# A two-layer cross-attention kernel whose inputs are handed over transposed and packed, with a reordered prologue

## The edit

The arrays are laid out otherwise before they are handed to the kernel: x and the output by partition, context, layer 0's weights, feed-forward and router weights and the experts transposed, the mask both as it is and transposed, and biases and weights packed into a few arrays, so that one transfer brings several. On the chip the transposes of context, masks, weights and experts go, with their copies out of PSUM. The context stays in SBUF for both layers. The transposed mask is scaled by GpSimd, into three buffers. The rows of -1 in the stacks come by DMA from a constant tile instead of from memsets. In the prologue only batches 0 and 1 are normalized and transposed ahead of the first scores; batches 2 to 7 are normalized by GpSimd and transposed between the scores of the filling pass. Ternary feed-forward weights are made partly by ScalarE and partly by GpSimd, during the batches of layer 0. The hardware loop over the middle batches of layer 0 is unrolled.

```diff
...
-            for b in range(-1, 2):
+            for b in range(-1, NB + 1):
                 body(b, b % 2)
                 if b in between:
                     between[b]()
-            with eng.Fori(1, NB // 2 - 1) as t:
-                body(t * 2, 0)
-                body(t * 2 + 1, 1)
-            for b in range(NB - 2, NB + 1):
-                body(b, b % 2)
...
+        def pre_apply(eng, part, applied):
+            for n in PRE_TILES[part]:
+                last = eng.tensor_scalar(xn_all[:, n, :], x_res[:, n, :], ln_mv[:, n, 0:1], ln_rstd[:, n:n + 1],
+                                         ALU.subtract, ALU.mult)
...
+            eng.dma_start(mask_in[:, :, :, :], inp["mask"][:, b, :, :, :]).then_inc(a.k_in, DMA)
+        def minus_load(eng, r):
+            for j in range(HPS):
+                rows_j = slice(j * HR, j * HR + 2)
+                eng.dma_start(k_blocks[r][rows_j, :, j, :].bitcast(F32),
+                              minus[rows_j, None, :].to_broadcast([2, SETS, S])).then_inc(minus_loaded[r], DMA)
...
-                    eng.wait_ge(att[0].cT_ps, NB)
-                    context_load(eng, a, 0)
                     mask_load(eng, a, 0)
                     eng.wait_ge(a.k_q, 1)
+                    eng.wait_ge(a.k_k, 1)
                     mask_load(eng, a, 1)
-                    eng.wait_ge(a.cT_ps, 1)
-                    context_load(eng, a, 1)
-                elif two_ahead(l, b) and after(b, -1):
-                    eng.wait_ge(a.cT_ps, b + 2)
-                    context_load(eng, a, b + 2)
-                    if l == 1:
-                        eng.wait_ge(a.k_q, b + 2)
-                        mask_load(eng, a, b + 2)
+                elif l == 1 and two_ahead(l, b) and after(b, -1):
+                    eng.wait_ge(a.k_q, b + 2)
+                    eng.wait_ge(a.k_k, b + 2)
+                    mask_load(eng, a, b + 2)
...
             a = att[0]
             x_load(0)
-            context_load(eng, a, 0)
-            column(bq[0], "L0_xattn_bq", qk_bias_loaded)
-            column(bk[0], "L0_xattn_bk", qk_bias_loaded)
+            eng.dma_start(b_all[:, :], inp["b"]).then_inc(bias_loaded, DMA)
             x_load(1)
-            eng.dma_start(ffn_raw[:, 0, :, :], inp["L0_ffn_w1"].rearrange("(c p) d -> p c d", p=P)).then_inc(ffn_loaded, DMA)
-            eng.dma_start(ffn_raw[:, 1, :, :], inp["L0_ffn_w2"].rearrange("d (c p) -> d c p", p=P)).then_inc(ffn_loaded, DMA)
-            eng.dma_start(conv_w[:, :, :], inp["L0_ffn_conv_w"].rearrange("(c p) o k -> p (c o) k", p=P)).then_inc(ffn_loaded, DMA)
-            eng.wait_ge(a.cT_ps, 1)
-            context_load(eng, a, 1)
             eng.wait_ge(const_ready, 2)
             for r in range(2):
                 eng.dma_start(q_dram[r][:, 0:DH, :], zeros[:, :]).then_inc(zero_stored, DMA)
-            for l in range(2):
-                column(bv[l], f"L{l}_xattn_bv", bias_loaded)
-                eng.dma_start(bo[l][:, :], inp[f"L{l}_xattn_bo"].partition_broadcast(P)).then_inc(bias_loaded, DMA)
-            column(bq[1], "L1_xattn_bq", bias_loaded)
-            column(bk[1], "L1_xattn_bk", bias_loaded)
+            x_load(2)
+            eng.dma_start(w_all[:, 2:4, :], inp["w"][:, 2:4, :]).then_inc(wvo_loaded, DMA)
+            eng.wait_ge(const_ready, 3)
+            eng.wait_ge(stack_zeroed[0], 2)
+            minus_load(eng, 0)
+            eng.dma_start(w_all[:, 4:8, :], inp["w"][:, 4:8, :]).then_inc(w1_loaded, DMA)
+            eng.dma_start(bo_all[:, :, :].rearrange("p l d -> p (l d)"),
+                          inp["bo"].partition_broadcast(P)).then_inc(bo_loaded, DMA)
+            eng.dma_start(ffn_w[:, :, :], inp["ffn_w"]).then_inc(ffn_loaded, DMA)
             eng.wait_ge(a.qk_lo, 1)
             parts_store(eng, a, 0)
-            for n, dst in enumerate((w_raw[:, 4, :], wk[1][:, :], wv[1][:, :], wo[1][:, :])):
-                eng.dma_start(dst, inp[f"L1_xattn_W{'qkvo'[n]}"]).then_inc(w1_loaded, DMA)
+            eng.wait_ge(zero_stored, 2 * DMA)
             hold(eng, a.to_dram, 2 * DMA)
-            eng.wait_ge(zero_stored, 2 * DMA)
-            eng.wait_ge(stack_zeroed[0], 1)
-            stack_loads(eng, a, 0, 0, 0)
+            for half in range(2):
+                stack_loads(eng, a, 0, 0, half)
+            eng.wait_ge(stack_zeroed[1], 2)
+            minus_load(eng, 1)
             eng.wait_ge(a.qk_lo, 2)
             parts_store(eng, a, 1)
-            eng.wait_ge(stack_zeroed[1], 1)
-            stack_loads(eng, a, 0, 0, 1)
+            eng.dma_start(ctxT[:, 2:NB, :], inp["ctxT"][:, 2:NB, :]).then_inc(ctx_loaded[1], DMA)
             hold(eng, a.to_dram, 4 * DMA)
-            eng.wait_ge(stack_zeroed[1], 2)
             eng.wait_ge(a.stack[0], 5 * DMA)
             stack_loads(eng, a, 1, 1, 0)
-            eng.dma_start(conv_b[:, :], inp["L0_ffn_conv_b"].rearrange("(c p) -> p c", p=P),
-                          allow_slow_non_contiguous=True).then_inc(ffn_loaded, DMA)
-            eng.dma_start(router_raw[:, :], inp["L1_ffn_router_w"]).then_inc(ffn_loaded, DMA)
+            eng.dma_start(conv[:, :, :], inp["conv"]).then_inc(conv_loaded, DMA)
+            eng.dma_start(conv_rows[:, :, :].rearrange("p k h -> p (k h)"),
+                          inp["conv_rows"].partition_broadcast(P)).then_inc(conv_loaded, DMA)
+            eng.dma_start(routerT[:, :], inp["router"]).then_inc(conv_loaded, DMA)
             attention_sync(eng, 0, "main 0")
             eng.wait_ge(consts, 1)
             eng.dma_start(slots_dram.rearrange("(p t r) w -> p t (r w)", p=P, r=RING),
                           x_ring[:, None, :, :].rearrange("p o r w -> p o (r w)").to_broadcast(
                               [P, SLOTS // P // RING, RING * ROW])).then_inc(zero_stored, DMA)
-            eng.wait_ge(wT_ps, 6)
-            eng.wait_ge(wT_sb, 3)
-            for e in range(4):
-                expert_load(eng, e)
+            eng.dma_start(experts[:, :], inp["experts"].rearrange("p e w f -> p (e w f)")).then_inc(experts_loaded, DMA)
...
-            dst = out.rearrange("b (i p) d -> p (b i) d", p=P)
...
-                eng.dma_start(dst[:, g * GT:(g + 1) * GT, :], x_res[:, g * GT:(g + 1) * GT, :]).then_inc(out_stored, DMA)
+                eng.dma_start(out[:, g * GT:(g + 1) * GT, :], x_res[:, g * GT:(g + 1) * GT, :]).then_inc(out_stored, DMA)
...
-                        hold(eng, a.kT_ps, b + 1)
-                    eng.tensor_scalar(mask_q[r][:, :, :], mask_in[:, :, :], -MASK_A * MASK_B, 1.0,
+                    eng.tensor_scalar(mask_q[r][:, :, :], mask_in[:, 0, :, :], -MASK_A * MASK_B, 1.0,
                                       ALU.mult, ALU.mult).then_inc(a.k_q, 1)
+                    if exists(b - 1):
+                        hold(eng, a.t_ps, b * 16)
+                    eng.tensor_scalar(mask_k[(b + 2) % 3][:, :, :], mask_in[:, 1, :, :], MASK_B, 1.0,
+                                      ALU.mult, ALU.mult).then_inc(a.k_k, 1)
                 if exists(b + 1):
                     max_parts(b + 1, 0)
...
+                if l == 0 and isinstance(b, int) and b == -1:
+                    pre_apply(eng, 3, x_rest)
...
+            eng.wait_ge(const_ready, 7)
+            pre_power(2)
+            eng.wait_ge(ln_pre.rstd, 6)
+            pre_apply(eng, 2, x_rest)
...
+            def ternary():
+                eng.wait_ge(f_tern, 4)
+                eng.wait_ge(conv_loaded, 3 * DMA)
+                eng.tensor_scalar(ffn_w[:, :, :], ffn_w[:, :, :], ROUND, 1.0, ALU.subtract, ALU.min).then_inc(f_tern, 1)
+                eng.tensor_scalar(conv_w, conv_w, wq_stat[:, 2:3], None, ALU.mult).then_inc(f_tern, 1)
+                eng.tensor_scalar(conv_rows[:, :, :], conv_rows[:, :, :], wq_stat[:, 2:3], None, ALU.mult).then_inc(f_tern, 1)
+            def ternary_taps():
+                eng.wait_ge(f_tern, 7)
+                eng.tensor_scalar(w2[:, :, :].rearrange("p c d -> p (c d)"), ffn_w[:, 1, :], -1.0, None, ALU.max)
+                eng.tensor_scalar(ffn_w[:, 0, :], ffn_w[:, 0, :], -1.0, None, ALU.max).then_inc(f_tern, 1)
+                eng.wait_ge(f_tern, 8)
+                eng.tensor_tensor(w1_taps[:, :, :], conv_rows[:, :, :],
+                                  ffn_w[:, 0, None, 0:TAPPED * P].to_broadcast([P, 3, TAPPED * P]), ALU.mult).then_inc(f_tern, 1)
...
-            attention_gpsimd(eng, 0, "main 0", {-1: add_output_bias, 0: routing_constants})
+            attention_gpsimd(eng, 0, "main 0", {-1: add_output_bias, 0: routing_constants, 1: ternary, NB - 2: ternary_taps})
...
-        def expert_copy(eng, u):
-            eng.wait_ge(fc_ps, u + 1)
-            eng.activation(experts[:, u * EC * P:(u + 1) * EC * P], ps[:, BANKS_E[u % 3], :], ACT.Copy).then_inc(fc_done, 1)
-            if u % 2 == 1 and u // 2 + 4 < E:
-                expert_load(eng, u // 2 + 4)
...
-        def mask_copy(eng, t):
-            a = att[1]
-            eng.wait_ge(a.kT_ps, t + 1)
```

(225 more changed lines are left out.)

289 lines of the change are left out of this document (96 added, 193 removed).

## The program it belongs to

```python
# x, ctx: (8, 256, 128) f32; mask: (8, 1, 256, 256) int32; 16 heads of 8
x = x + L0_xattn(_layernorm(x), ctx, ctx, Wq, bq, ...)      # q @ Wq.T + bq, softmax(q k / sqrt(8)) v, @ Wo.T + bo
x = x + L0_ffn(_layernorm(x), w1, conv_w, conv_b, w2)       # BitLinear 128->512, depthwise conv of 3, silu, BitLinear 512->128
x = x + L1_xattn(_layernorm(x), ctx, ctx, mask, Wq, ...)    # q @ Wq + bq, logits + mask * -1e9, softmax, @ Wo + bo
x = x + L1_ffn(_layernorm(x), router_w, fc1_w, fc2_w)       # 8 experts 128->512->128, the best 2 of each token

def bit_linear(x, w):        # rows of x quantized to 8 bits, w to {-1, 0, 1} by its mean absolute value
    xq = x + stop_gradient(act_quant(x) - x)
    wq = w + stop_gradient(weight_quant(w) - w)
    return einsum('bsd,hd->bsh', xq, wq)
```

## Baseline

| | before |
|---|---|
| time, median of 3 (lowest to highest) | 558.51 us (558.17 to 558.65) |
| the profiled execution's own time | 561.08 us |
| its span | 559.3 us |
| TensorE matmuls busy | 468.7 us (84%) |
| VectorE busy | 349.4 us (62%) |
| ScalarE busy | 315.9 us (56%) |
| GpSimd busy | 219.3 us (39%) |
| mean granted TensorE clock | 0.956 |
| TensorE busy, 0 to 30 us | 11.8 us |
| TensorE busy, 285 to 425 us (layer 1 attention) | 132.8 us of 140 |

### Its profile

How to read it: one execution, slowest core, us unless ns; L and a number is a source line. 1 busy time by engine, 2 the same in 40 slices (tenths; PEclk the granted TensorE clock), 3 DMA queues, 4 the chain that set the end, 5 groups by cost and what they waited for, 6 DMA issues and landing times.

```text
span 559.3 us, 12334 instructions
## 1 busy us (share of the span) xinstructions
PE 468.7 (84%) x3838; PEld 384.9 (69%) x3838; DVE 349.4 (62%) x1270; ACT 315.9 (56%) x692; POOL 219.3 (39%) x451
## 2 busy tenths in 40 slices
PE   3399899999998788958999999988999896589970
PEld 1277667777775567747878777766776596489970
DVE  6757588777873389987878786786876234022203
ACT  3127567777766467755866565755655563155640
POOL 7943321223122125445011124434345367755550
PEclk9999899999999999957999999999999899699995
DMA  7613243324305980034552242332300201322107
GB/s 176 189 44 102 80 134 92 102 77 134 98 29 221 424 301 19 11 123 153 153 152 93 65 140 93 106 101 83 119 27 18 64 21 35 88 68 70 49 14 225
DMA packets 52265, 60.03 MB, mean 107 GB/s; under 512 B 7633, under 2 KB 43354, under 8 KB 50928
## 3 DMA queue, kind: packets, MB, share of 16 engines
q1 hardware_dynamic: 46672, 52.73, 30.4%
q0 software_dynamic: 2272, 4.24, 2.4%
q10 hardware_dynamic: 3264, 2.36, 1.4%
HBM read 30.01 MB, written 29.23 MB: 106 GB/s over the span
## 4 chain that ended last, share of the span: by engine, by line
PE 45%; DVE 9%; issue 4%; ACT 4%; another core or an unknown queue 4%; DMA 3%; DVEq 1%; SPq 0%; POOL 0%; POOLq 0%; ACTq 0%
PE ps L1685 6%; PE ps L1739 6%; PE ps L1779 6%; PE ps L1928 5%; PE ps L1938 5%; PE ps L1782 5%; ACT probs L1030 2%; PE ps L1670 1%; PE ps L1635 1%; DMA k_blocks<-y_dram 1%; PE ps L1906 1%; DVE ps L1312 1%; DVE qk_parts L1322 1%; PE ps L1822 1%
## 5 line engine op out<-in xcount | busy, mean ns | idle before, releaser
L1030 ACT ACTIVATE probs<-ps 128x512 f32<-128x512 f32 x256 | 147.2, 597 | 80.7 <-PE ps L1782 71.5
L1685 PE MATMUL ps<-k_blocks,q_stacks 128*128 128x256 f32 x512 | 120.9, 321 | 11.2 <-DMA k_blocks<-k_dram 5.7
L1312 DVE CUSTOM_DVE_ANT_0 ps<-ps,mask_q 128x256 f32<-128x256 f32 x256 | 102.8, 453 | 35.0 <-PE ps L1685 33.9
L1782 PE MATMUL ps<-q_stacks,k_blocks 128*128 128x256 f32 x512 | 105.9, 290 | 0.5 <-DMA q_stacks<-maxT 0.3
L1336 DVE TENSOR_REDUCE row_max<-ps 128x2 f32<-128x512 f32 x128 | 84.3, 688 | 29.6 <-PE ps L1685 28.4
L1782 PEld LDWEIGHTS ps<-q_stacks,k_blocks 128*128 128x128 f32 x512 | 87.4, 190 | 20.6 <-issue 11.1
L1685 PEld LDWEIGHTS ps<-k_blocks,q_stacks 128*128 128x128 f32 x512 | 82.3, 200 | 17.7 <-DMA k_blocks<-k_dram 6.0
L1739 PE MATMUL ps<-probs,v_aug 128*32 128x256 f32 x1024 | 69.9, 391 | 5.2 <-ACT probs L1030 3.7
L800 POOL TENSOR_SCALAR max_split<-row_max 128x16 fp32r<-128x16 f32 x32 | 6.5, 204 | 159.8 <-issue 61.7
L1779 PE MATMUL ps<-mask_k,neg_mask_eye 128*128 128x512 f32 x128 | 54.8, 428 | 2.4 <-ACT probs L1030 2.2
L745 POOL DMA_INDIRECT y_dram<-x_ring x39 | 41.1, 1053 | 27.4 <-ACT x_ring L1115 16.1
(11 more groups left out here) (229 smaller groups left out, 815.1 us busy)
## 6 DMA issues: line engine op xcount, KB each, us to landing
slots_dram<-x_ring SPq DMA_DIRECT2D x1, 10400.0 KB, 28.8
q_stacks<-q_dram SPq DMA_DIRECT2D x32, 256.0 KB
q_dram<-qk_parts SPq DMA_DIRECT2D x16, 384.0 KB, 3.6
k_dram<-qk_parts SPq DMA_DIRECT2D x16, 384.0 KB, 4.0
k_blocks<-k_dram SPq DMA_DIRECT2D x128, 48.0 KB
x_ring<-slots_dram SPq DMA_DIRECT2D x39, 65.0 KB
ctx_in<-ctx SPq DMA_DIRECT2D x16, 128.0 KB, 2.2
mask_in<-mask_Bx1xSxS_ik SPq DMA_DIRECT2D x8, 256.0 KB, 2.9
```

Source lines behind the costliest of these rows:

```text
L1030: eng.activation(probs[:, n // HPS % 2, n % HPS, :, :].rearrange("p k q -> p (k q)"), ps[:, head_bank(BANKS_T, n)[0], :], ACT.Exp).then_in ...
L1312: last = eng.tensor_tensor_reduce(out=scored, in0=scored, in1=mask_q[t % 2][:, i, :], scale=1.0, scalar=-3.0e38, op0=ALU.add, op1=ALU.max, ...
L1685: mm = eng.matmul(ps[:, bank, i * S:(i + 1) * S], q_stack[r][:, st, i * P:(i + 1) * P], k_blocks[r][:, st, j, :], start=True, stop=True)
L1782: mm = eng.matmul(ps[:, bank, k * S:(k + 1) * S], k_blocks[r][:, st, j, k * P:(k + 1) * P], q_stack[r][:, st, :], start=(l == 0), stop=(l ...
```

## Forecast, written ahead of the run

The prediction took a chain of waits to bound the prologue, TensorE the attention loops, and VectorE's row maxima to limit the gain at layer 1's start; 8.7 + 4 + 3 = 15.7 us off 558.5 gives about 543, between 535 and 551.

## On the chip

Change in run time: -2.5%.

| | before | after |
|---|---|---|
| time, median of 10 (lowest to highest) | 558.34 us (556.57 to 560.25) | 544.38 us (541.26 to 547.14) |
| ratio, 95% interval | | 0.9751 (0.9727 to 0.9774) |
| the profiled execution's own time, and its span | 561.08, 559.3 us | 544.14, 542.4 us |

The change takes 14.0 us off the median. The two profiled executions lie 16.9 us apart, since the one of the kernel before was 2.7 us above its own median. Medians hold all executions and ratios leave out slow ones, over 1.5% above the fastest of the same kernel, which matters most in the first experiment, where two of four are slow and the trace is of one of them.

What follows compares the result with a forecast made beforehand.

Steps and rivals of the forecast that it cites:

- the shorter prologue: Prologue: moving twelve transposes of x behind the first scores and issuing batch 0's store and loads first gains 8.7 us.
- TensorE's work in the loops: Attention loops of both layers: removed context and mask transposes save 5.8 us on TensorE, some 4 reaching the end.
- the unrolling: Layer 0's loop over the middle batches: unrolling it was put at zero.
- the third term: Layer 1's start, first score to first masked logits: sixteen expert transposes cost TensorE some 7 us, only about 3 come off.
- GpSimd's extra work on the masks: Masks and ternary weights on GpSimd: extra work put at zero, since GpSimd is only 39% busy.
- the strongest danger: Layer 1's start: GpSimd's late pieces and the single expert load delay row maxima and stacks, giving 562 us; slower: chance 0.04.

Runs made afterwards that it cites:

- the first experiment: The changed kernel with the load of layer 1's first mask issued ahead of the 10.4 MB slot fill and the 4 MB expert load: 544.94 us, ratio 0.9668.

## Afterwards

### Why the prediction was right

The change makes the kernel 14.0 us faster (558.34 to 544.38 us, ratio 0.9751, 0.9727 to 0.9774). 543 us was forecast, from a prologue that would start the first score 8.7 us earlier, 4 us for transposes taken out of TensorE-bound loops, and 3 us where layer 1 begins.

The main cause is the shorter prologue. The first logits of layer 0 start at 35.8 us instead of 45.0, 9.2 of the 16.9 us between the two profiled executions (the one of the kernel before was 2.7 us above its median). A second trace of the old prologue has them at 43.4, and the changed kernels that keep the new prologue lie between 35.5 and 36.5, so the gain is 7 to 9.5 us. The size was right; the reason was right in part. The prediction saw the twelve transposes of x behind which the first score stood. With these put in front again, the first score came at 24.9 us and the first logits at 37.8: they are worth 2.0 us of the 9.2. The other 7.2 come from the rest of the prologue: 5.3 from an earlier first score (24.9 instead of 30.2) and 1.9 from a shorter filling pass (12.9 instead of 14.8).

The rows show where the 5.3 us come from. Timelines of TensorE's products for batch 0, of ScalarE's parts and of the store that takes them to DRAM, and of VectorE's normalization of batches 2 to 7, before:

```profile
9.65 1.06 PE L1646 MATMUL ps<-ctxT,wk 128*128 128x256 f32 x2
...
12.06 0.38 ACT L942 ACTIVATE ctxT<-ps 128x256 f32<-128x256 f32 x1 [3.07 <-PE ps L1641]
12.34 0.68 ACT L946 ACTIVATE qk_parts<-ps,bq 128x512 fp32r<-128x512 f32 x1
...
14.54 0.53 SPq L498 DMA_DIRECT2D q_dram<-qk_parts  x1
...
22.82 3.85 DVE L1582 TENSOR_SCALAR probs<-x_res,ln_mv,ln_rstd 128x128 f32<-128x128 f32 x12
```

after:

```profile
8.42 1.06 PE L1547 MATMUL ps<-ctxT,w_all 128*128 128x256 f32 x2
...
9.51 1.26 ACT L910 ACTIVATE qk_parts<-ps,b_all 128x512 fp32r<-128x512 f32 x2 [2.23 <-PE ps L1547]
...
11.71 0.60 SPq L489 DMA_DIRECT2D q_dram<-qk_parts  x1
```

and VectorE's normalization with the transposes of x put in front again:

```profile
19.19 3.16 DVE L415 TENSOR_SCALAR probs<-x_res,ln_mv,ln_rstd 128x128 f32<-128x128 f32 x12
```

The products of batch 0 are done 1.2 us earlier, and ScalarE, which before waited for batch 1's transposed context and copied it first, now makes the parts as soon as the products are there: the store leaves 2.8 us earlier. Batch 1's parts start on ScalarE at 16.5 us instead of 20.7 (before they waited for TensorE's products, now they wait for that store). Behind them VectorE normalizes batches 2 to 7, from 19.2 us instead of 22.8; and the transposes, which before waited for all twelve tiles, start after the first eight where they are put in front again. These 3.6 and 1.7 us make the 5.3. The shorter filling pass goes with the feed-forward weights' transposes that left it. These parts were read from the traces and not taken apart by runs.

The second cause is TensorE's work in the loops. With 52 unread transposes back in them and nothing else the kernel took 552.1 us (ratio 0.9874, 0.9809 to 0.994). Layer 1's loop went from an average of 166.2 us to 170.3, and in two traces without the change it was 171.1 and 169.4. So nearly all of the 4.0 us between the two profiled executions there is TensorE's transposes, 0.10 us each. The prediction gave both loops 4 us together, and the transposes measure 4.9: the cause was right and the size a little small. Layer 0 went from 138.7 to 133.5. Of those 5.2 us about 1.9 are a stretch of half clock (1.2 instead of 2.4 GHz) that the traced execution of the kernel before happened to have, 0.8 the transposes, some 0.5 the unrolled loop (alone in the kernel before it made no time: ratio 1.0023, 0.999 to 1.0057). The last 2 us went with the context's loads, copies and hand-overs, which was argued and not isolated. The prediction had put the unrolling at nothing, and the time bears that out.

The step that failed is the third term. In the stretch from the first score of layer 1 to the first masked logits 3 us were to come off for the expert transposes. 1.7 came off (23.2 to 21.5 us), and TensorE's transposes are not the reason. Another 1.8 us came off ahead of the first score, where stack loads were waited for. With the 64 transposes back between the first scores, unread, the kernel took 542.74 us (ratio 0.9702, 0.9642 to 0.9762), not more than without, and the stretch took 19.7 us. The prediction let TensorE's freed time count. In its place the traces show TensorE waiting 5.2 us for VectorE's row maxima there, 2.1 before the change, and the half clock for 27.4 of 40 us instead of 17.2. Sixteen PSUM copies of ScalarE and other hand-overs went as well, and which of these gave the 1.7 us was not isolated.

Not in the sum was a loss of 3.3 us in the feed-forward stage (48.6 to 51.9 us). The prediction put GpSimd's extra work on the masks at nothing because GpSimd is only 39% busy, but a busy share says nothing of what an in-order engine makes others wait for. It named the single expert load as the strongest danger, but for the row maxima and the stacks, at 562 us; it struck elsewhere and smaller. The 4 MB load stands with the 10.4 MB fill ahead of layer 1's first mask in one queue; the mask landed 38.5 us after its issue, GpSimd waited 12.2 us for it with a normalization behind it in its order, and TensorE 4.0 us for that. With the mask issued first the stage took 48.5 us, and 48.4 in a second kernel with that edit, against 51.5 to 52.0 in the four without. That these 3.4 us reach the end is not shown: the two kernels took 544.94 and 542.31 us, with ratios of 0.9668 (0.9567 to 0.9769) and 0.97 (0.9647 to 0.9754), and in their traces only 0.8 and 0.4 us of the gain are left at the end.

Nor was TensorE's clock in the sum. Over all executions on record the mean granted clock is 0.959 for the kernel before (24 executions) and 0.941 for the changed one (12), which is 46 and 64 us at the half clock. Among executions of one kernel the longer ones have more of it: the changed kernel took 541.26 us in the one execution at 0.956 and 542.88 to 547.14 in the eleven at 0.936 to 0.944. Over 70 executions of eight kernels it comes to 0.26 us for each us at half clock. By this estimate the lower clock took back some 4 to 5 us of the change. That a low clock makes an execution long, and not a long wait the clock low, is not shown.

The last stage gave back 1.7 us between the two traces. The kernel before, merely unrolled, differs there by 3.2 us from itself, so this is no effect that could be put down to the change. The good hit of the total, 543 against 544.38, is luck in part: gains in the prologue and in layer 0 that the prediction had not seen made up for a third term that was too large, for the mask and for the clock.

### What to carry to other kernels

Before a small load that an in-order engine will wait for, look at what stands ahead of it in its queue: one large transfer where there were several small ones can make a wait far from where it is used. Transposes on TensorE are worth removing where TensorE is busy nearly throughout; where another engine sets the pace removing them can gain nothing, and the clock may fall. An engine's small busy share is no reason to put its new work at nothing: look at what stands behind that work in its order. A prologue's gain is read at the first instruction of the stage that runs at the limit, not at the first score.
